# B/C/G stage of a recurrent mixer: outermost convolution tap split off to ScalarE and GpSimd, four sum buffers, G as 32x32 products, experts one group later

### What is the reference?

```python
proj = input_states @ in_proj_w.T            # gate, hidden (64 heads x 64), B and C (8 groups x 128), dt
h_BC = silu(conv1d(h_BC, conv_w, taps=4, causal, per channel) + conv_b)
hidden, Bx, Cx = split(h_BC)
# in chunks of 32 tokens:
Gm = einsum('bcihn,bcjhn->bcijh', C_c, B_c)  # 32x32 block for each chunk and group
M  = Gm * L                                  # L: decays between tokens of the chunk
Yd = einsum('bcijh,bcjhp->bcihp', M, hid_c)  # + D_res + state term, then gate, norm, out_proj
# experts (32 of rank 16), for each token
hU = einsum('bth,shr->btsr', h, U);  out = einsum('bts,btsr,srh->bth', g, hU, V)
```

### Which lines change?

Of the four taps, VectorE now adds only two (delays of one and two tokens). ScalarE writes the tap of three tokens' delay into a buffer of its own (three of them), and GpSimd adds it to the sum, for which there are now four buffers. G is made as 32 products of 32x32 for each group, written side by side into one bank and copied out by one instruction. Each expert step after the up product moves one group later, and the down product has a bank of its own. GpSimd's scaling of the output weights is cut from four pieces of 2048 columns in the last four groups to eight pieces of 1024 columns, one in each group. The zeroing of the second half of `mb` moves from the start of the program behind GpSimd's first build of the head-pair stream, since two of the new buffers and the third tap buffer lie in that area.

```diff
-            pool.memset(mb[:, :, :, :, :], 0.0).then_inc(pool_const, 1)
+            pool.memset(mb[:, 0, :, :, :], 0.0).then_inc(pool_const, 1)
...
+            def add_far(g, u):
+                pool.wait_ge(bc_near, 4 * g + u + 1)
+                d = cv[u].rearrange("p (b t) -> p b t", b=2)[:, :, TAPS - 1:SEQ]
+                f = far[(4 * g + u) % 3].rearrange("p (b t) -> p b t", b=2)[:, :, TAPS - 1:SEQ]
+                pool.tensor_tensor(d, d, f, ALU.add).then_inc(bc_conv, 1)
...
-            for w in range(2, GROUPS + 2):
+            for g in range(GROUPS):
+                w = g + 2
+                for u in range(3):
+                    add_far(g, u)
                 if w > 2:
                     pool.wait_ge(bcp_done, 4 * (w - 1))
                     hi_part(w % 4, w % 2, 32 * (w // 4 + 1))
-                if w >= GROUPS - 2:
-
+                add_far(g, 3)
+                if g == 0:
                     pool.wait_ge(wout_in, 16)
-                    c = slice((w - GROUPS + 2) * (CT // 4), (w - GROUPS + 3) * (CT // 4))
-                    pool.tensor_tensor(w_out[:, c, :], w_out[:, c, :], norm_w[:, c, None].broadcast_to([P, CT // 4, EMB]), ALU.mult)\
-                        .then_inc(pool_const, 1)
+                c = slice(g * (CT // 8), (g + 1) * (CT // 8))
+                pool.tensor_tensor(w_out[:, c, :], w_out[:, c, :], norm_w[:, c, None].broadcast_to([P, CT // 8, EMB]), ALU.mult)\
+                    .then_inc(pool_const, 1)
...
             m_build(0, 0, 0, 0, 0, 0)
+            pool.wait_ge(bc_silu, 4 * GROUPS)
+            pool.memset(mb[:, 1, :, :, :], 0.0).then_inc(pool_const, 1)
...
-            def bc_first_tap(g, u):
+            def bc_outer_taps(g, u):
                 act.wait_ge(bcp_done, 4 * g + u + 1)
-                if 4 * g + u >= 2:
-                    act.wait_ge(bc_silu, 4 * g + u - 1)
+                if g >= 1:
+                    act.wait_ge(bc_silu, 4 * g + u - 3)
                 tile = INTER // P + (u // 2) * GROUPS + g
-                act.activation(cv[u % 2], bank[u][:, :], ACT.Identity, scale=conv_w[:, tile, TAPS - 1:TAPS],
-                               bias=conv_b[:, tile:tile + 1]).then_inc(bc_tap, 1)
+                act.activation(cv[u], bank[u][:, :], ACT.Identity, scale=conv_w[:, tile, TAPS - 1:TAPS],
+                               bias=conv_b[:, tile:tile + 1])
+                if 4 * g + u >= 3:
+                    act.wait_ge(bc_conv, 4 * g + u - 2)
+                f = far[(4 * g + u) % 3].rearrange("p (b t) -> p b t", b=2)[:, :, TAPS - 1:SEQ]
+                act.activation(f, bank[u][:, :].rearrange("p (b t) -> p b t", b=2)[:, :, 0:SEQ - TAPS + 1], ACT.Copy,
+                               scale=conv_w[:, tile, 0:1]).then_inc(bc_far, 1)
...
             def g_blocks(g):
 
                 act.wait_ge(g_done, g + 1)
-                for i in range(2):
-                    src = bank[4 + i][:, :].rearrange("p (t c) -> p t c", t=HT)
-                    for q in range(4):
-                        last = act.activation(gc[32 * q:32 * q + 32, i * HT:(i + 1) * HT, g, :],
-                                              src[32 * q:32 * q + 32, :, 32 * q:32 * q + 32], ACT.Copy)
-                last.then_inc(g_ready, 1)
+                act.activation(gc[:, :, g, :], bank[4][:, 0:TT * CS].rearrange("p (t i) -> p t i", t=TT), ACT.Copy)\
+                    .then_inc(g_ready, 1)
...
-                    dve.wait_ge(bc_tap, 4 * g + u + 1)
+                    dve.wait_ge(bc_far, 4 * g + u + 1)
                     tile = INTER // P + (u // 2) * GROUPS + g
-                    for ins in conv(cv[u % 2], bank[u][:, :], lambda k: conv_w[:, tile, k:k + 1], bc_conv):
+                    for ins in conv(cv[u], bank[u][:, :], lambda k: conv_w[:, tile, k:k + 1], bc_near, TAPS - 1):
                         link(ins)
-                    if u == 0:
+                    if u == 2:
                         weigh_experts(g)
...
                 for t in range(TT):
-                    last = pe.matmul(bank[4 + t // HT][:, (t % HT) * P:(t % HT + 1) * P], bt[g % 2][:, t * P:(t + 1) * P],
-                                     ct[g % 2][:, t * P:(t + 1) * P], start=True, stop=True)
+                    for r in range(4):
+                        toks = slice(t * P + CS * r, t * P + CS * r + CS)
+                        last = pe.matmul(bank[4][CS * r:CS * r + CS, t * CS:(t + 1) * CS], bt[g % 2][:, toks], ct[g % 2][:, toks],
+                                         start=True, stop=True, skip_group_check=True)
...
-                elif g < GROUPS:
-                    bc_project(g, 0)
-                    expert_up(g)
-                    bc_project(g, 1)
-                    bc_project(g, 2)
-                    expert_turn(g)
-                    bc_project(g, 3)
-                if g >= 1:
+                else:
+                    if g < GROUPS:
+                        bc_project(g, 0)
+                    expert_turn(g - 1)
+                    if g < GROUPS:
+                        bc_project(g, 1)
+                        expert_up(g)
+                        bc_project(g, 2)
                     g_product(g - 1)
-                if g < TT:
-                    expert_down(g)
+                    if g < GROUPS:
+                        bc_project(g, 3)
+                    expert_down(g - 1)
```

More of the change, by code:

```diff
@@ L143, in build @@
         mb = carve(2 * HT * 4 * P).rearrange("p (s t h i) -> p s t h i", s=2, t=HT, h=4)
+        cv += [area[:, at[0] - i * HALF:at[0] - (i - 1) * HALF] for i in (4, 3)]
+        far = [hs] + [area[:, at[0] - i * HALF:at[0] - (i - 1) * HALF] for i in (2, 1)]
         assert at[0] <= AREA
@@ L250, in build @@
         bcp_done = sem("bcp_done")
-        bc_tap = sem("bc_tap")
+        bc_far = sem("bc_far")
+        bc_near = sem("bc_near")
         bc_conv = sem("bc_conv")
@@ L373, in place @@
                 if isinstance(n, int) and n < 2:
-                    sp_.wait_ge(pool_const, 5)
+                    sp_.wait_ge(pool_const, (5, 14)[n])
                 else:
@@ L624, in bc_silu_of, with expert_turned, expert_gate @@
                 dst = (bt, ct)[u // 2][g % 2]
-                act.activation(dst[:, (u % 2) * HALF:(u % 2 + 1) * HALF], cv[u % 2], ACT.Silu).then_inc(bc_silu, 1)
+                act.activation(dst[:, (u % 2) * HALF:(u % 2 + 1) * HALF], cv[u], ACT.Silu).then_inc(bc_silu, 1)
             def g_blocks(g):
                 act.wait_ge(g_done, g + 1)
-                for i in range(2):
-                    src = bank[4 + i][:, :].rearrange("p (t c) -> p t c", t=HT)
-                    for q in range(4):
-                        last = act.activation(gc[32 * q:32 * q + 32, i * HT:(i + 1) * HT, g, :],
-                                              src[32 * q:32 * q + 32, :, 32 * q:32 * q + 32], ACT.Copy)
-                last.then_inc(g_ready, 1)
-            bc_first_tap(0, 0)
-            bc_first_tap(0, 1)
-            exps(0)
+                act.activation(gc[:, :, g, :], bank[4][:, 0:TT * CS].rearrange("p (t i) -> p t i", t=TT), ACT.Copy)\
+                    .then_inc(g_ready, 1)
+            bc_outer_taps(0, 0)
+            bc_outer_taps(0, 1)
+            exps(0)
+            def expert_turned(g):
+                act.wait_ge(huT_done, g + 1)
+                act.activation(huT[g % 2], bank[7][:, :], ACT.Copy).then_inc(huT_ready, 1)
+            def expert_gate(g):
+                act.wait_ge(moe_done, g + 1)
+                act.activation(gff[:, g, :], bank[5][:, 0:EMB], ACT.Silu).then_inc(gff_ready, 1)
             for g in range(GROUPS + 1):
@@ L642, in _ @@
                     if g < GROUPS and (g, u) not in ((0, 0), (0, 1)):
[L643 to L648, removed]
+                        bc_outer_taps(g, u)
+                    if 4 * g + u >= 2 and (g < GROUPS or u < 2):
+                        bc_silu_of(g if u >= 2 else g - 1, (u - 2) % 4)
+                    if u == 0 and g >= 2:
+                        expert_gate(g - 2)
+                    if u == 1 and g >= 1:
+                        expert_turned(g - 1)
                 if g >= 1:
                     g_blocks(g - 1)
-                if g < TT:
-                    act.wait_ge(moe_done, g + 1)
-                    act.activation(gff[:, g, :], bank[6][:, 0:EMB], ACT.Silu).then_inc(gff_ready, 1)
+            expert_gate(GROUPS - 1)
             def first_tap(c, n):
@@ L933, in weigh_experts, with conv @@
                                   pe_[:, t, :, None].broadcast_to([P, EXPERTS, RANK]), ALU.mult).then_inc(hug_ready, 1)
-            def conv(dst, src, w, last_sem):
+            def conv(dst, src, w, last_sem, taps=TAPS):
                 d = dst.rearrange("p (b t) -> p b t", b=2)
                 s = src.rearrange("p (b t) -> p b t", b=2)
-                for k in range(1, TAPS):
+                for k in range(1, taps):
                     ins = dve.scalar_tensor_tensor(d[:, :, k:SEQ], s[:, :, 0:SEQ - k], w(TAPS - 1 - k),
```

(35 more changed lines are left out.)

### What does the profiler show before the change?

How to read it: one execution, slowest core, us unless ns; L and a number is a source line. 1 busy time by engine, 2 the same in 40 slices (tenths; PEclk the granted TensorE clock), 3 DMA queues, 4 the chain that set the end, 5 groups by cost and what they waited for, 6 DMA issues and landing times.

```text
span 818.5 us, 14877 instructions
## 1 busy us (share of the span) xinstructions
PE 718.0 (88%) x5407; PEld 475.8 (58%) x5407; DVE 600.4 (73%) x907; ACT 349.2 (43%) x623; POOL 360.0 (44%) x290
## 2 busy tenths in 40 slices
PE   2368988589999999999999999999386999999997
PEld 2154554366666666666766666666353666666654
DVE  5998999646777657777477777775856669688686
ACT  1256766544434453434443434344432425243231
POOL 2520133446776557766566776673001303213050
PEclk9779999989999999999999999999688899999998
DMA  6921000041323312333133323321400000000000
GB/s 210 360 72 27 26 13 14 1 91 40 75 67 64 66 40 65 64 65 75 36 67 61 73 65 65 65 49 29 154 1 1 1 2 2 14 1 2 14 2 26
DMA packets 120120, 44.30 MB, mean 54 GB/s; under 512 B 72832, under 2 KB 118144, under 8 KB 119808
## 3 DMA queue, kind: packets, MB, share of 16 engines
q1 hardware_dynamic: 120064, 43.53, 21.7%
HBM read 34.08 MB, written 1.05 MB: 43 GB/s over the span
## 4 chain that ended last, share of the span: by engine, by line
PE 66%; DVE 19%; issue 5%; ACT 4%; POOL 3%; SPq 1%; DMA 1%; DVEq 0%; POOLq 0%; ACTq 0%
PE bank L1238 29%; PE bank L1391 12%; PE bank L1378 8%; DVE area L940 7%; PE bank L1510 3%; PE bank L1363 3%; DVE wt L826 3%; PE bank L1491 2%; PE bank L1458 2%; PE bank L1474 2%; PE bank L1265 2%; PE bank L1499 2%; DVE area L1120 2%; DVE area L1101 1%; PE bank L1226 1%
## 5 line engine op out<-in xcount | busy, mean ns | idle before, releaser
L940 DVE SCALAR_TENSOR_TENSOR area<-bank,conv_w_sb,area 128x510 f32<-128x510 f32 (+2 forms) x288 | 213.6, 744 | 28.1 <-DVE area L940 7.5
L1238 PE MATMUL bank<-xh,wt 128*128 128x512 f16 x640 | 209.2, 383 | 7.5 <-DVE area L940 5.6
L424 POOL TENSOR_TENSOR wt<-wring,w_scale 128x512 f16<-128x512 f32 x72 | 76.1, 1057 | 187.6 <-PE bank L1238 173.3
L1238 PE MATMUL bank<-xl,wt 128*128 128x512 f16 x320 | 122.2, 382 | 0.0
L1391 PE MATMUL bank<-big,area 128*128 128x256 f32 (+1 forms) x512 | 121.2, 380 | 0.8 <-DVE area L986 0.8
L1238 PEld LDWEIGHTS bank<-xh,wt 128*128 128x128 f16 x640 | 62.6, 98 | 96.0 <-issue 27.6
L826 DVE SCALAR_TENSOR_TENSOR wt<-wring,wt 128x512 f16<-128x512 f32 x72 | 87.8, 1219 | 30.1 <-POOL wt L424 30.1
L469 POOL TENSOR_TENSOR ssq<-ssq,area 128x512 f32<-128x512 f32 x64 | 82.7, 1292 | 44.1 <-ACT area L674 44.1
L973 DVE COPY area<-bank 128x512 f32<-128x512 f32 x64 | 43.8, 685 | 78.6 <-PE bank L1363 78.6
L1391 PEld LDWEIGHTS bank<-big,area 128*128 128x128 f32 x512 | 92.4, 190 | 11.2 <-DVE area L986 1.0
L668 ACT ACTIVATE area<-area 128x512 f32<-128x512 f32 x64 | 40.3, 630 | 131.3 <-DVE area L940 131.3
(11 more groups left out here) (211 smaller groups left out, 1232.0 us busy)
## 6 DMA issues: line engine op xcount, KB each, us to landing
wring<-w_in_dram SPq DMA_DIRECT2D x144, 128.0 KB, 2.3
area<-area SPq DMA_DIRECT2D x128, 64.0 KB, 2.2
big<-w_out_dram SPq DMA_DIRECT2D x1, 4096.0 KB, 21.3
x_sb<-x_dram SPq DMA_DIRECT2D x2, 512.0 KB, 4.4
window<-window_dram SPq DMA_DIRECT2D x1, 1024.0 KB, 7.8
reached<-reached_dram SPq DMA_DIRECT2D x1, 1024.0 KB, 10.9
big<-w_gate_dram SPq DMA_DIRECT2D x1, 1024.0 KB, 5.0
big<-w_up_dram SPq DMA_DIRECT2D x1, 1024.0 KB, 7.1
```

The lines of the kernel that those rows point to most:

```text
L424: pool.tensor_tensor(wt16[:, slot, 0, :, :, :].rearrange("p a k c -> p (a k c)"), wring[:, raw_slot, :, :, :].rearrange("p a k c -> p (a k ...
L940: ins = dve.scalar_tensor_tensor(d[:, :, k:SEQ], s[:, :, 0:SEQ - k], w(TAPS - 1 - k), d[:, :, k:SEQ], ALU.mult, ALU.add)
L1238: last = pe.matmul(dst, left(a, k), right(b, k), start=(k == 0 and i == 0), stop=(k == KE - 1 and i == 2))
```

### What were the times without the change?

| | |
|---|---|
| time, median of 3 runs (lowest to highest) | 820.25 us (815.72 to 821.82) |
| profiled execution, its own time | 820.33 us |
| its span in the profile | 818.5 us |
| busy over the span: TensorE, VectorE, ScalarE, GpSimd | 718.0, 600.4, 349.2, 360.0 us |
| busy from 64 to 154 us (the groups): TensorE, VectorE, ScalarE, GpSimd | 78.52, 85.11, 60.16, 21.52 us |
| busy from 122.20 to 135.10 us (one late group): the same | 10.84, 12.62, 8.44, 4.62 us |
| granted TensorE clock from 64 to 154 us, share of full | 1.00 |

### Faster or slower?

The changed kernel took 808.96 us, the median of 4 runs (802.55 to 812.64), against 820.38 us for the kernel before (815.72 to 821.82). The profiled execution took 810.07 us, with a span of 808.2 us.

The account below looks back on a forecast made before the run. VectorE was taken to bound the groups, then a GpSimd ring of 11.0 us: 6.0 us less over seven periods, 2.2 more from the last low part, minus about 1, 1 and 0.3, about 6 us: 814 us, range 806 to 822.

Parts of the forecast that it names:

- the sum: Over the whole kernel: the forecast gains less the forecast losses, about 6 us, giving 814 us.
- VectorE bounded the groups: In the eight groups: VectorE sets the period, with 12.62 us of a late group's 12.90 being its work.
- a ring through GpSimd: In each group: a cycle of dependent VectorE and GpSimd work sets the period, 10.1 us, about 11.0 with handovers and slowed adds.
- The first group: At the start of the eight groups: the first one runs slower, a loss of about 1 us.
- The last group: In the last of the eight groups: its low part of the weights gives 2.2 us more.
- The zeroing: Zeroing that now delays the second build of the head-pair stream: a loss of 1 us.
- The end of the groups: Behind the eight groups: the extra add undoes the one copy of G, a loss of 0.3 us.
- The price of G: On TensorE in each group: the 64 short instructions of the 32x32 form take 1.7 to 3 us, against 2.0 before.
- TensorE's work: In each group: TensorE's busy time of 10.84 us hardly falls.
- the case against: On TensorE: G's small products cost 5 us a group, kernel about 829 us; slower by over 1% had chance 0.09.
- ScalarE's work: In each group: ScalarE's busy time goes from 8.44 us to about 9.1.

### Why was the prediction right in its range and off in its terms?

The forecast was 814 us with a range of 806 to 822 and 0.38 on faster by over 1%. The time was 808.96 us, ratio 0.9875. The direction was right. The gain was 11.4 us, about twice the 6 us that the sum gave, and the greatest chance (0.53) had been put on a time within 1%, which the measured ratio is not. That the time lies in the range is partly luck: nearly all terms erred on one side. VectorE's first copy of the head-pair stream, the first work behind the groups, came 13.51 us earlier. The profiled executions kept 10.3 us of that. Kept whole, it would have given about 807 us, at the edge of the range.

**The main cause of the measured gain** is two things that shortened the groups of B and C and their end: the scaling of the output weights by GpSimd left VectorE's low part of the weights alone, and G became short on TensorE and ScalarE. With only these two made in the kernel before, and the convolution left wholly with VectorE as it was, the kernel took 806.10 us and the head-pair stream began 13.61 us earlier. With the whole change it took 808.96 us and began 13.51 us earlier. The scaling alone gave 5.65 us of that (time 811.64 us), and the new G on top of it 7.96. The new G was not run without the scaling moved, so the shares hold in this order only. The far tap's move to ScalarE and GpSimd gave nothing that can be seen: with the tap given back to VectorE in the changed kernel, and the scaling still placed behind VectorE's fourth unit, the time was 805.18 us, and the stream began 2.45 us earlier still (1.46 counted from when each execution entered the groups).

**That VectorE bounded the groups** was right for the late ones, where it worked 12.62 of 12.90 us. In the early ones, of 11.38 us, it waited 1.07 us for ScalarE, whose tap stood behind the eight small copies of G. The low part of the weights took 2.88 us beside GpSimd's scaling and 0.68 without. Moving the scaling beside instructions that read PSUM brought it back to 0.68, and the period fell by 1.50 us, from 12.88 to 11.38. The Trainium skill, in "SBUF — State Buffer", section "Who interferes with whom", says that a VectorE instruction with two SBUF inputs contends with a GpSimd instruction that reads SBUF, and that one with at most one SBUF input, outside the two-port modes, does not. The traces agree: the low part (two SBUF inputs) went from 0.68 to 2.88 us beside the scaling, while the taps (one input in PSUM) stayed at about 0.75 us each beside GpSimd.

**That taking the tap makes a ring through GpSimd** was right, and so was its order: low part, two taps, add, scaling, three adds, high part. The step that failed is its size. The forecast had 10.1 us of work and 11.0 with handovers and adds slowed beside VectorE for every period. It measured 10.02 us in early groups and 10.39 in late ones; the first period alone was longer, 11.70. Three of the four adds kept their 1.27 us. Only the one that runs beside the low part of the attention weights took 1.64. Seven periods took 73.31 us and not 77.0, which is 3.7 us of the missed gain.

**The first group** was to cost 1 us. Its low part came out 1.27 us earlier (at 64.47 us, before at 65.74), though this execution entered the groups 0.76 us later; the group itself was 2.03 us shorter. ScalarE wrote the third unit's tap at 61.05 us, ahead of a function table load of 1.28 us. Before the change, with two sum buffers, that tap had to wait for the first SiLU and so for the table load (tap at 62.71 us).

**The last group** gave more than 2.2 us. In it VectorE was done with its taps at 139.83 us and before at 153.71, a lead of 13.88, which is 2.97 more than at that group's low part (148.69 - 137.78 = 10.91). The shorter low part gave 2.2 of it, and the tap that VectorE no longer does 0.75, which the sum left out.

**The zeroing** was to cost 1 us by delaying the second build. It took 1.80 us on GpSimd, but at VectorE's first copy behind the long decay products (188.17 us before, 174.34 after) the lead was still 13.83. No cost of it shows.

**The end of the groups** was to lose 0.3 us, because the extra add undoes the short copy of G. It lost 13.88 - 13.51 = 0.37. The trace adds that the stream's first tap now also waits, on ScalarE, for the last expert tile, which comes a group later. From VectorE's last tap of the groups to its first of the stream were 6.32 us (before, 5.95). With the tap given back to VectorE, and so without the add, it was 4.63, and where the short G was made in the kernel before, without the later experts too, 2.68. So the add undid 1.69 us and the later experts 1.95. All together: 82.95 - 73.31 + 1.27 + 2.97 - 0.37 = 13.51 us of lead, of which the profiled executions kept 10.3, with a lower granted clock in the changed one.

**The price of G** was put at 1.7 to 3 us a group, from narrow products that had taken 27 ns apiece. It was 0.76 us for 64 instructions, 12 ns apiece. So TensorE's work did not stay near 10.84 us a group but fell to 9.51, with 0.88 us of idle time ahead of G in each late group, and the case against (G at 5 us, the kernel at 829) was far off. ScalarE's work stayed at 8.40 us where 9.1 was forecast. What this step left out matters more: the sum gave the new G no gain at all, and had only a loss of 0.3 us at the end, where the add undoes the one copy. In the kernel before with the scaling moved, the new G took 78.36 - 74.40 = 3.96 us off the seven periods and another 3.76 off the end. The estimate took its rate from narrow products that all go to the whole array, while those of G go to four different parts of it. The Trainium skill, in "TensorE: Matmul & The Clock Gate", Part 1, puts the smallest distance between starts at about 25 ns. The Trainium skill says in Part 3 of the same page that small products in different 32x32 tiles of the array run at the same time. The 12 ns here agrees with the second and lies below the first.

**What the prediction did not ask** is whether the kernel would be as fast with VectorE's tap left in place. VectorE's own work with all taps is 10.67 us in a late group once nothing blocks it, and the ring is 10.39. The first could have been estimated ahead: 12.62 - 2.20, the excess of the low part, is 10.42 us, less than the 11.0 us forecast for the ring. The difference of the two, not the 3 us taken from VectorE, is what the move could give a group.

### What carries over to other kernels?

When work moves off a full engine, compare the new ring's length with what the old engine would need once it is not blocked or kept waiting, and count as the move's gain only the difference. Before moving work, look for one instruction whose duration differs between groups (here 0.68 and 2.88 us) and see what runs beside it. Moving GpSimd's scaling mended it and gave 5.65 of the 13.5 us. And before counting on a term's removal from a ring, look for the next ring: here leaving out 1.89 us of work a group on GpSimd shortened the period by only 0.21.

### What did the runs show of the hardware?

- Small fp32 products with results in four different groups of 32 partitions went at 12 ns an instruction (64 in 0.76 us, granted clock 1.00), where 128x128 ones took 122 ns.
- The blocking between VectorE and GpSimd goes both ways. The low part took 0.68 us alone, 2.88 beside the scaling, and 1.38 in the changed kernel's first group beside an add. GpSimd's scaling of 1024 columns took 1.89 us, and 2.27 when the low part of the attention weights ran beside it. GpSimd's add took 1.27 and 1.64 us.
- TensorE stood idle for 1.97 us in the changed kernel and 1.98 in the kernel before, at the same place and both times behind 20 us of full work. Behind it the granted clock was 0.60 and 0.54 for two stretches of 2 us in the changed kernel and 1.00 in the kernel before. So the same code ran at the lower level in one execution and not in the other, and nothing in the code explains it. The lead was 13.83 us ahead of this place and 12.2 at the end of the layer.
